# The second sample's projections and the turn of attended rows move into the middle of an attention step

## Chip, cores and metric

The kernel runs on one core of a Trainium2 chip. The metric is the device time of one execution in microseconds; 2851.96 us is the median of three executions of the kernel before (2850.18 to 2858.47).

## What is computed

Sixteen samples of 256 rows and 256 channels go through two transformer layers. Cut to what matters here, the second layer's attention is, for each sample:

```python
def _L1_attn_ref(hidden_states, W_attn, b_attn, W_proj, b_proj):
    qkv = hidden_states @ W_attn + b_attn
    q, k, v = jnp.split(qkv, 3, axis=-1)          # each to 32 heads of 8
    scores = jnp.einsum('bhqd,bhkd->bhqk', q, k) / jnp.sqrt(jnp.float32(D))
    scores = jnp.where(causal, scores, jnp.float32(MASKED_BIAS))
    scores = scores + alibi * m
    probs = jax.nn.softmax(scores, axis=-1)
    attn = jnp.einsum('bhqk,bhkd->bhqd', probs, v)
    return attn.transpose(0, 2, 1, 3).reshape(B, S, E) @ W_proj + b_proj

# in reference(), layer 1
h = _layernorm(x, axis=-1) * (1 + ca) + sa
x = x + ga * _L1_attn_ref(h, ...)
```

Around it stand the first layer (windowed attention with 16 query heads, a mixture of experts) and the second layer's gated feed-forward with a Walsh-Hadamard transform.

## The kernel before

All weights are kept in SBUF as two float16 parts (high and low), and every product of activations and weights is three matmuls (high by high, low by high, high by low: `mm3`, L734 to L736). A loop of 8 passes works on two samples at a time, s = 0 and 1. Within a pass one list, `ORDER`, fixes the order of the work on all engines: steps `at0` (first attention), `ff0` (experts), `at1` (second attention) and `ff1` (feed-forward), with other items placed between the steps by tables (`AFTER_AT1` for the steps of `at1`). Each engine's block walks the same list and issues its own part of each item, so an engine's queue is in program order, and semaphores join the engines.

The 32-head attention has 16 groups of 4 heads, 0 to 7 of sample 0 and 8 to 15 of sample 1, in steps u = 0 to 18. In step u:

- PE: first scores of group u (`seen_first`, L949, L951); turned maxima of group u - 1 (`turn_max`, L974); second scores of group u (`seen_second`, L961, L963); turned scores of group u - 1 (`turned_scores`, L991 to L999); attended values of group u - 3 (`attend1`, 36 matmuls of 9 columns by `mm3`).
- DVE: the maximum is added to the queries (`add_max`, L1492, from PSUM into qsm); in odd steps from 5 on the attended values of two groups are divided by their sums (`attended`, L1531, L1533); then the held items; the row maxima of group u in two reductions and their split into two float16 parts (`max1`, L1500, L1504, L1511, L1514); a third of the low part of the weights of group u - 2 (`p1_lo`, L1522).
- ACT: the high part of the weights of group u - 2 (L1176, two pieces), then the exponentials of group u - 1 (L1169).
- POOL: the other two thirds of the low part of group u - 2 (L1335).

The items placed between those steps: `lna`, `lnb`, `lnc`, `lnd` are a layer norm in four parts (statistics; normalised rows, L1621; transposes on PE, L748, with scale and shift on DVE, L1629, and the high part on ACT, L1241; the low part on DVE, L1637). `q1`, `k1`, `v1` are the projections of a sample: 14 matmuls on PE into PSUM bank 2 (`misc`), the high part on ACT (L1125) and the low part on DVE (L1372). `at` turns the attended rows (4 transposes, L748, then L1125 and L1372 into q1h and q1l), and `pj` is the output projection from them, with its residual on DVE (L1379, L1380). When the low parts of q1 and k1 are done, SP stores both to DRAM (L708, L711) and loads them back stacked as qst and kst (L721): the half for groups 8 to 11 once group 3's turned scores are done, the other after those of group 7. The first scores of step 8 wait for the first half.

On PE, ACT and POOL an item comes after the whole step. On DVE the kinds in `HELD_KINDS` are held over into the next step and stand there ahead of `max1`:

```python
HELD_KINDS = ("lnb", "lnd", "q1", "k1", "v1", "at")
HELD = {_w + 1: [_m for _m in _l if _m[0] in HELD_KINDS] for _w, _l in AFTER_AT1.items() if _w < 16}
```

The 16 transposes, projections and turns of a pass share bank 2 in the order of the list (`MISC`), each waiting until the one before is free.

## Time and profile before

| | us |
|---|---|
| median of three executions | 2851.96 |
| lowest, highest | 2850.18, 2858.47 |
| the profiled execution | 2855.7 |
| its span, first to last instruction | 2853.6 |
| PE busy | 2435.1 (85%) |
| DVE busy | 2223.3 (78%) |
| ACT busy | 1657.1 (58%) |
| POOL busy | 1522.1 (53%) |

The profile is of one execution. Its span is the time from the first to the last instruction, and 2.1 us lie around it. A matmul's end is modelled, so starts are the safer numbers; the mean granted clock of the execution is 0.958 of full speed.

### The profile page before, as it was taken

To read this page: it belongs to the slowest core of one execution; us is meant where nothing else is said; L and a number is where in the kernel's file an instruction comes from. 1 tells how busy PE (TensorE), PEld (TensorE's weight loads), DVE (VectorE), ACT (ScalarE), POOL (GpSimd) and SP (SyncE) were. 2 spreads that over 40 slices of the span, in tenths; PEclk is the share of its full clock that TensorE was granted. 3 is DMA by queue.
4 is the path that set the end of the run, shared out by engine and by line. 5 is a ranking of instruction groups with operands and counts; after the bars stand their busy time and mean duration, and the time that the engine had idled before them with its cause. 6 is when DMAs were issued, how large, how long until landed. Compare 5 with 4: busy or idle time off the path is not lost.

```text
span 2853.6 us, 71711 instructions
## 1 busy us (share of the span) xinstructions
PE 2435.1 (85%) x22617; PEld 1818.8 (64%) x22617; DVE 2223.3 (78%) x5896; ACT 1657.1 (58%) x5029; POOL 1522.1 (53%) x1932
## 2 busy tenths in 40 slices
PE   3698888888888988989889898898888888888987
PEld 2367665676655856667666676667665676655866
DVE  7787787878778796877878768787787877778686
ACT  3684457745477364863658545684457735477364
POOL 2583347834487244852458524684347833487244
PEclk7899999999999999999999999999999999999999
DMA  6100100001000100001000010000100001000110
GB/s 234 71 5 8 47 6 17 5 15 43 5 14 5 31 28 17 1 9 31 24 17 5 5 36 19 17 5 5 48 7 17 5 9 50 6 13 5 29 30 9
DMA packets 60843, 68.08 MB, mean 24 GB/s; under 512 B 6505, under 2 KB 53226, under 8 KB 60043
## 3 DMA queue, kind: packets, MB, share of 16 engines
q1 hardware_dynamic: 60430, 63.07, 7.1%
q8 instruction: 199, 3.26, 0.5%
q14 instruction: 214, 1.75, 0.2%
HBM read 46.20 MB, written 16.85 MB: 22 GB/s over the span
## 4 chain that ended last, share of the span: by engine, by line
PE 46%; DVE 21%; issue 13%; POOL 9%; ACT 6%; DVEq 1%; POOLq 0%; ACTq 0%
PE banks L734 11%; PE banks L736 11%; PE banks L735 11%; POOL arena L1286 5%; DVE small L1504 3%; PE banks L792 2%; ACT arena L1160 2%; PE banks L991 2%; ACT arena L1143 2%; POOL arena L1302 1%; DVE hf L1379 1%; PE banks L748 1%; DVE arena L1390 1%; DVE arena L1415 1%; DVE xs L1380 1%
## 5 line engine op out<-in xcount | busy, mean ns | idle before, releaser
L1344 POOL TENSOR_TENSOR farena<-farena 128x256 f16<-128x256 f32 x352 | 240.0, 685 | 497.5 <-ACT farena L1231 497.5
L1286 POOL TENSOR_SCALAR arena<-arena,small 128x128 f32<-128x128 f32 (+1 forms) x516 | 396.8, 780 | 97.3 <-DVE small L1430 97.2
L1335 POOL TENSOR_TENSOR arena<-arena 128x1024 f16<-128x1024 f32 x128 | 273.5, 2136 | 310.0 <-ACT arena L1176 309.8
L735 PE MATMUL banks<-htl,whi 128*128 128x256 f16 x1536 | 427.9, 279 | 0.0
L736 PE MATMUL banks<-hth,wlo 128*128 128x256 f16 x1536 | 427.7, 278 | 0.0
L734 PE MATMUL banks<-hth,whi 128*128 128x256 f16 x1536 | 427.3, 278 | 0.0
L1222 ACT ACTIVATE farena<-banks 128x256 f32<-128x256 f32 x352 | 134.7, 383 | 315.8 <-PE banks L736 261.6
L1302 POOL TENSOR_TENSOR arena<-arena 128x384 f32<-128x384 f32 x262 | 262.3, 1001 | 45.2 <-DVE arena L1403 45.2
L1169 ACT ACTIVATE arena<-banks 128x1536 f32<-128x1536 f32 x128 | 185.6, 1450 | 168.1 <-PE banks L999 167.9
L1160 ACT ACTIVATE arena<-arena,small 128x128 f32<-128x128 f32 (+1 forms) x516 | 279.2, 554 | 0.0
L734 PE MATMUL banks<-whi,hth 128*128 128x512 f16 (+2 forms) x652 | 224.4, 351 | 29.1 <-PEq L585 29.1
L1297 POOL TENSOR_TENSOR small<-small 128x3 f32<-128x3 f32 x262 | 231.1, 882 | 21.8
L1231 ACT ACTIVATE farena<-farena 128x256 f16<-128x256 f32 x352 | 145.6, 414 | 142.1 <-DVE farena L1465 133.2
L792 PE MATMUL banks<-con,arena 128*128 128x128 f32 x768 | 136.5, 287 | 105.9 <-POOL arena L1286 74.2
L736 PE MATMUL banks<-whi,htl 128*128 128x512 f16 (+2 forms) x652 | 224.8, 351 | 0.0
L735 PE MATMUL banks<-wlo,hth 128*128 128x512 f16 (+2 forms) x652 | 224.7, 351 | 0.0
L1134 ACT ACTIVATE arena<-banks 128x256 f16<-128x256 f32 (+1 forms) x256 | 126.6, 495 | 150.7 <-PE banks L792 150.7
L1143 ACT ACTIVATE arena<-banks 128x128 f32<-128x128 f32 x786 | 207.4, 283 | 0.0
L1176 ACT ACTIVATE arena<-arena 128x1024 f16<-128x1024 f32 (+1 forms) x256 | 201.2, 834 | 7.9
L1372 DVE SCALAR_TENSOR_TENSOR arena<-banks,arena 128x384 f16<-128x384 f32 x260 | 142.4, 548 | 80.4 <-ACT arena L1125 56.1
L762 PE MATMUL banks<-con,arena 128*128 128x128 f32 x780 | 139.7, 288 | 70.8 <-DVE arena L1372 54.2
L1474 DVE SCALAR_TENSOR_TENSOR farena<-farena,banks 128x256 f32<-128x256 f32 x352 | 145.9, 414 | 68.9 <-ACT farena L1222 66.5
(223 smaller groups left out, 8140.4 us busy)
## 6 DMA issues: line engine op xcount, KB each, us to landing
arena<-in_wall_dram SPq DMA_DIRECT2D x16, 730.0 KB, 6.3
gate<-gates_dram SPq DMA_DIRECT2D x32, 256.0 KB, 3.5
stacks<-vl SPq DMA_DIRECT2D x48, 128.0 KB, 2.9
qst<-stacks SPq DMA_DIRECT2D x128, 48.0 KB
kst<-stacks SPq DMA_DIRECT2D x128, 48.0 KB
xin<-in_x_dram SPq DMA_DIRECT2D x18, 256.0 KB, 2.7
stacks<-q1h SPq DMA_DIRECT2D x32, 128.0 KB, 2.4
out_dram<-xs SPq DMA_DIRECT2D x16, 256.0 KB, 2.6
```

The costliest lines, as they stand in the source:

```text
L734: nc.tensor.matmul(dst, lhs[0], rhs[0], start=start, stop=False, skip_group_check=skip)
L735: nc.tensor.matmul(dst, lhs[0], rhs[1], start=False, stop=False, skip_group_check=skip)
L736: return nc.tensor.matmul(dst, lhs[1], rhs[0], start=False, stop=stop, skip_group_check=skip)
L792: last = nc.tensor.transpose(bank[5][:, (2 * kt + k) * P:(2 * kt + k + 1) * P], smx[:, y, k, a:a + P], ident)
L1143: last = nc.scalar.activation(rb[:, t, k, :], bank[t][:, k * P:(k + 1) * P], ACT.Square, accum_out=ss[:, 3 * t + k:3 * t + k + 1])
L1160: nc.scalar.activation(a, a, ACT.Exp, bias=nb0[:, y, 2 * t + k:2 * t + k + 1], scale=rs0[:, e % 4, 3 * t + k:3 * t + k + 1], accum_out=sm0 ...
L1176: nc.scalar.activation(p1h[:, y, a:b], p1[:, y, a:b], ACT.Copy).then_inc(at_hi.handle, 1)
L1286: nc.gpsimd.tensor_scalar(a, a, ri0[:, y, 2 * t + k:2 * t + k + 1], None, ALU.mult).then_inc(p_norm.handle, 1)
L1297: nc.gpsimd.tensor_tensor(rs0[:, u % 4, k3], ms[:, k3], half[:, 0:3], ALU.pow)\
L1302: nc.gpsimd.tensor_tensor(a, a, b, ALU.add).then_inc(rope_sum.handle, 1)
L1335: nc.gpsimd.tensor_tensor(p1l[:, y, 0:1024], p1[:, y, 0:1024], p1h[:, y, 0:1024], ALU.subtract).then_inc(lo_pool.handle, 1)
L1344: nc.gpsimd.tensor_tensor(fl[:, z, :], fa[:, (n - 1) % 3, :], fh[:, z, :], ALU.subtract)\
```

## The change

A new table `MID_AT1` takes five items out of `AFTER_AT1` and puts them into the middle of a step. `lnc` of sample 1 (layer norm of the second attention) goes from after step 2 to the middle of step 3, `q1` from after 3 to 4, `k1` from after 4 to 5, `v1` from after 6 to 7, `at` of sample 0 from after 11 to 12. `lnd` goes from after step 2 to after step 3 (so on DVE it is held into step 4). The middle of a step is, on PE, between `seen_second` and `turned_scores`; on ACT, between the high parts and the exponentials; on POOL, ahead of its low part (where none of the five has work); on DVE, between `max1` and `p1_lo`. `q1`, `k1`, `v1` and `at` are no longer held.

```diff
-AFTER_AT1 = {1: [("lna", 2, 1), ("lnb", 2, 1)], 2: [("lnc", 2, 1), ("lnd", 2, 1)], 3: [("q1", 1)], 4: [("k1", 1)], 6: [("v1", 1)],
-             11: [("at", 0)], 12: [("pj", 0), ("lna", 3, 0)],
-             13: [("lnb", 3, 0)], 14: [("lnc", 3, 0), ("lnd", 3, 0)], 16: [("ff1", 0)], 17: [("ff1", 1)]}
+MID_AT1 = {3: [("lnc", 2, 1)], 4: [("q1", 1)], 5: [("k1", 1)], 7: [("v1", 1)], 12: [("at", 0)]}
+AFTER_AT1 = {1: [("lna", 2, 1), ("lnb", 2, 1)], 3: [("lnd", 2, 1)],12: [("pj", 0), ("lna", 3, 0)], 13: [("lnb", 3, 0)], 14: [("lnc", 3, 0), ("lnd", 3, 0)], 16: [("ff1", 0)], 17: [("ff1", 1)]}
...
-HELD_KINDS = ("lnb", "lnd", "q1", "k1", "v1", "at")
+HELD_KINDS = ("lnb", "lnd")
...
-    if _item[0] == "at0":
+    if _item[0] == "at1":
+        _uses = [_m for _m in MID_AT1.get(_item[1], []) if _m[0] in MISC_KINDS]
+    elif _item[0] == "at0":
...
                     if u < W1G:
                         seen_second(u)
+                    for item in MID_AT1.get(u, []):
+                        stage(item)
                     if 0 <= u - 1 < W1G:
                         turned_scores(u - 1)
...
                             p1_hi(u - 2)
+                        for mid in MID_AT1.get(u, []):
+                            stage(mid)
                         if 0 <= u - 1 < W1G:
                             exps1(u - 1)
...
                     elif kind == "at1":
+                        for mid in MID_AT1.get(item[1], []):
+                            stage(mid)
                         w = item[1] - 2
...
                     if u < W1G:
                         max1(u)
+                    for item in MID_AT1.get(u, []):
+                        stage(item)
                     if 0 <= u - 2 < W1G:
                         p1_lo(u - 2)
```

In the changed kernel all lines behind the tables have numbers higher by 1 to 9.

PE's queue before, around step 4: the end of the q1 projection (L736, L1078), then first scores, turned maxima, second scores and the start of the turned scores.

```order
L736 MATMUL banks<-hth,wlo 128x256
L1078 MATMUL banks<-ones,rows 128x256
...
L949 MATMUL banks<-tri,idb 128x512
L951 MATMUL banks<-kst,qst 128x512
...
L974 MATMUL banks<-idh,mcols 128x128 x2
...
L961 MATMUL banks<-kst,qst 128x512
L963 MATMUL banks<-tri,idb 128x2x128
...
L991 MATMUL banks<-qsm,kst 128x256 x2
```

PE's queue of the changed kernel at the same place: first scores (L950), turned maxima (L975), second scores (L962, L964), then q1 (L735 to L1081), then the turned scores (L992).

```order
L950 MATMUL banks<-tri,idb 128x512
L952 MATMUL banks<-kst,qst 128x512
...
L975 MATMUL banks<-idh,mcols 128x128 x2
...
L962 MATMUL banks<-kst,qst 128x512
L964 MATMUL banks<-tri,idb 128x2x128
...
L735 MATMUL banks<-hth,whi 128x256
L736 MATMUL banks<-htl,whi 128x256
L737 MATMUL banks<-hth,wlo 128x256
...
L1081 MATMUL banks<-ones,rows 128x256
...
L992 MATMUL banks<-qsm,kst 128x256 x2
```

The projection stood ahead of the first scores and stands now between the second scores and the turned scores of the same step.

DVE's queue before, step 12 of the attention: the addition (L1492), the low part of the turned attended rows (L1372), reductions (L1500, L1504), split (L1511, L1514), low part of the weights (L1522), the output projection's residual (L1379).

```order
L1492 TENSOR_TENSOR qsm<-banks,qst 128x256
...
L1372 SCALAR_TENSOR_TENSOR q1l<-banks,q1h 128x512
...
L1500 TENSOR_REDUCE small<-banks 128x4
...
L1504 TENSOR_REDUCE small<-banks 128x4
...
L1511 SCALAR_TENSOR_TENSOR mcols<-small,modt 128x8
...
L1514 SCALAR_TENSOR_TENSOR mcols<-small,mcols 128x8
...
L1522 TENSOR_TENSOR arena<-arena 128x512
...
L1379 TENSOR_TENSOR hf<-banks,gate 128x512
...
L1380 TENSOR_TENSOR xs<-hf,xs 128x512
```

DVE's queue of the changed kernel at the same place; the addition is L1499, the low part L1379, the split L1518 and L1521, the residual L1386.

```order
L1499 TENSOR_TENSOR qsm<-banks,qst 128x256
...
L1507 TENSOR_REDUCE small<-banks 128x4
...
L1511 TENSOR_REDUCE small<-banks 128x4
...
L1518 SCALAR_TENSOR_TENSOR mcols<-small,modt 128x8
...
L1521 SCALAR_TENSOR_TENSOR mcols<-small,mcols 128x8
...
L1379 SCALAR_TENSOR_TENSOR q1l<-banks,q1h 128x512
...
L1529 TENSOR_TENSOR arena<-arena 128x512
...
L1386 TENSOR_TENSOR hf<-banks,gate 128x512
...
L1387 TENSOR_TENSOR xs<-hf,xs 128x512
```

The low part of `at` stood ahead of the reductions and stands now behind the split; the queues of steps 4, 5 and 7 change in the same way for q1, k1 and v1.

## Rows read from the trace of the kernel before

**Rows 1.** The page's first part: busy time, share of the span, instructions.

```profile
PE 2435.1 (85%) x22617; PEld 1818.8 (64%) x22617; DVE 2223.3 (78%) x5896; ACT 1657.1 (58%) x5029; POOL 1522.1 (53%) x1932
```

**Rows 2.** The addition on DVE (L1492): idle time before it, times, by releaser.

```profile
  PE banks L974: 28.2, 22
```

**Rows 3.** Timeline of PE, steps 3 and 4 of pass 2: start, us, instruction.

```profile
673.93 0.37 PE L734 MATMUL banks<-hth,whi 128*128 128x256 f16 x1
...
675.58 0.38 PE L949 MATMUL banks<-tri,idb 128*128 128x512 bf16 x1
...
676.01 0.28 PE L974 MATMUL banks<-idh,mcols 128*128 128x128 f16 x2
...
676.97 0.39 PE L991 MATMUL banks<-qsm,kst 128*128 128x256 f16 x2
...
678.07 0.17 PE L734 MATMUL banks<-v1h,arena 128*128 128x9 f16 x1
...
678.99 0.27 PE L734 MATMUL banks<-hth,whi 128*128 128x256 f16 x1
```

**Rows 4.** Timeline of DVE, steps 3 to 8 of pass 2 (in brackets the idle time).

```profile
674.45 0.69 DVE L1522 TENSOR_TENSOR arena<-arena 128x512 f16<-128x512 f32 x1
676.41 0.42 DVE L1492 TENSOR_TENSOR qsm<-banks,qst 128x256 f16<-128x256 f32 x1 [1.27 <-PE banks L974]
676.76 0.68 DVE L1372 SCALAR_TENSOR_TENSOR q1l<-banks,q1h 128x512 f16<-128x512 f32 x1
...
681.34 0.42 DVE L1492 TENSOR_TENSOR qsm<-banks,qst 128x256 f16<-128x256 f32 x1 [0.85 <-PE banks L974]
...
685.55 0.42 DVE L1492 TENSOR_TENSOR qsm<-banks,qst 128x256 f16<-128x256 f32 x1
...
690.48 0.42 DVE L1492 TENSOR_TENSOR qsm<-banks,qst 128x256 f16<-128x256 f32 x1 [1.33 <-PE banks L974]
...
694.68 0.41 DVE L1492 TENSOR_TENSOR qsm<-banks,qst 128x256 f16<-128x256 f32 x1
```

**Rows 5.** Timelines of PE, POOL and DVE, steps 7 and 8 of pass 2.

```profile
691.03 0.39 PE L991 MATMUL banks<-qsm,kst 128*128 128x256 f16 x2
...
695.18 2.13 POOL L1335 TENSOR_TENSOR arena<-arena 128x1024 f16<-128x1024 f32 x1 [1.58 <-ACT arena L1176]
...
696.86 0.50 DVE L1511 SCALAR_TENSOR_TENSOR mcols<-small,modt 128x8 f16<-128x8 f32 x1
```

**Rows 6.** SP's queue, steps 5 to 7, and busy times from 692 us.

```profile
682.88 2.29 SPq L711 DMA_DIRECT2D stacks<-vl  x3
...
689.93 0.38 SPq L721 DMA_DIRECT2D kst<-stacks  x1
...
692.00:694.00 2.00, 1.63 (x43) 1.14 (x41) 1.93 (x4) 1.45 (x1) 1.60 (x1) 1.00 0.04 12
```

**Rows 7.** Timelines of PE and DVE, step 12 of pass 2.

```profile
712.49 0.27 PE L734 MATMUL banks<-whi,q1h 128*128 128x256 f16 x1
...
714.01 0.38 PE L949 MATMUL banks<-tri,idb 128*128 128x512 bf16 x1
...
713.08 0.20 DVE L1514 SCALAR_TENSOR_TENSOR mcols<-small,mcols 128x8 f16<-128x8 f32 x1
...
714.21 0.69 DVE L1379 TENSOR_TENSOR hf<-banks,gate 128x512 f32<-128x512 f32 x1 [0.26 <-PE banks L1104]
```

**Rows 8.** DVE and POOL, step 14 of pass 2, and L1621: shortest, median, longest ns.

```profile
721.33 2.54 DVE L1621 TENSOR_SCALAR xn<-xs,small 128x256 f32<-128x256 f32 x2
...
721.51 2.21 POOL L1335 TENSOR_TENSOR arena<-arena 128x1024 f16<-128x1024 f32 x1 [1.37 <-ACT arena L1176]
...
L1621 DVE TENSOR_SCALAR xn<-xs,small x96: 399/701/2273, 196.1 to 2811.7; 128x256 f32<-128x256 f32 x96
```

**Rows 9.** Busy times (PE, PEld, DVE, ACT, POOL), granted clock, DMA share, GB/s.

```profile
672.00:674.00 2.00, 2.00 (x44) 1.66 (x43) 1.97 (x3) 1.17 (x2) 1.95 (x1) 0.50 0.00 0
...
718.00:720.00 2.00, 2.00 (x45) 1.40 (x43) 1.97 (x3) 1.19 (x1) 2.00 (x2) 0.65 0.01 4
```

## Prediction

> **What bounds the kernel now.** I read the profile page's first part, then what the stage that the edit touches waits for, then the timelines of its engines in the second of the eight pairs. That page gives PE 85% and DVE 78% of a span of 2853.6 us [rows 1]: no engine is full, so what counts is which wait ends last in the stage that the edit touches. That stage is the 32-head attention, run once for each of the 8 pairs. In step u, group u has its maxima and group u - 1 its turned scores, in one chain: turned maxima on PE (L974), their addition on DVE (L1492), DVE's two reductions and the split of the maximum (L1500 to L1514), turned maxima again. Over the program the addition on DVE sat idle 28.2 us in 22 waits for L974 [rows 2], 3.5 us per pair: the most that an edit of this order can win there.
>
> The waits lie where a projection stands ahead of a step. The q1 projection starts at 673.93, and only then come the first scores (675.58) and L974 (676.01), while DVE had nothing more to do from 674.45 + 0.6 = 675.05; its addition starts at 676.41 after 1.27 us of idle time [rows 3, 4]. The same happens for k1 (0.85 us) and v1 (1.33 us) [rows 4].
>
> Durations that I use below, all from start to start [rows 3, 4]: first scores 0.43 (675.58 to 676.01); turned maxima to DVE's addition 0.40 (676.01 to 676.41); turned maxima and second scores 0.77 (I take it a little under the 0.96 between 676.01 and 676.97, in which PE also waited for the addition); turned scores 1.10 (676.97 to 678.07); attended values 0.92 (to 678.99); on DVE the addition 0.34 (676.41 to 676.76, rounded), a low part 0.6 (its 0.68 less the overlap with the next), addition to split 2.18 (694.68 to 696.86) [rows 4, 5]. A projection of 14 matmuls takes 1.52 (712.49 to 714.01) [rows 7]. So from the start of turned scores to the next turned maxima, with nothing between, 1.10 + 0.92 + 0.43 = 2.45.
>
> In steps without a projection another loop decides. POOL starts on its piece of a group's weights 4.15 us after that group's turned scores start (group 6: 691.03 to 695.18) and takes 2.13. DVE's small split L1511, whose inputs lie in SBUF, is held meanwhile: that of group 8 starts at 696.86 and ends at 697.36, just after POOL's 695.18 + 2.13 = 697.31 [rows 5]. So the turned scores of group w fix the split of group w + 2, and with it that group's turned scores: even and odd groups are two interleaved chains. The Trainium skill, SBUF — State Buffer, Who interferes with whom, says that a DVE operation with two SBUF inputs and a GpSimd operation that reads SBUF exclude each other for the whole instruction, and the first to start wins; the trace agrees: the 0.50 of L1511 ends 0.05 behind POOL's piece.
>
> **The change part by part.** Nothing is added or removed; five items move within the stage, on PE, DVE, ACT and POOL, where POOL's part of each is empty. SP's own list is unchanged; it only starts when the moved splits are done.
>
> *q1, k1, v1 on PE.* Worked out in the second pair.
> Step 4: without q1 in front, L974 of group 3 can start at 673.93 + 0.43 = 674.36, and the addition starts when DVE is free, 675.05 in place of 676.41: 1.35 earlier. q1 now needs DVE's low part of the activations (lnd, moved into step 4, 0.61), so it starts at 675.05 + 0.34 + 0.61 + 0.05 = 676.05, the turned scores at 677.6, and the next addition at 677.6 + 2.45 + 0.40 = 680.45 in place of 681.34: 0.9 earlier.
> Step 5: k1 stands behind L974 (680.05) and the second scores: 680.05 + 0.77 + 1.52 = 682.35 is the start of group 4's turned scores, and the next addition comes at 682.35 + 2.85 = 685.2 in place of 685.55: 0.35 earlier. PE has the same work in these steps in either order, so the 1.35 shrinks.
> Step 6: before, the turned scores of group 4 stood 0.55 behind the addition (as 691.03 behind 690.48), at 681.9 [rows 4, 5]; they are now 0.45 later. POOL then runs from 686.5 to 688.65, group 6's split ends at 688.95, its L974 starts there, and its addition at 689.35 in place of 690.48 [rows 4]: 1.1 earlier.
> Step 7: group 6's turned scores at 688.95 + 0.77 + 1.52 = 691.25, against 691.03 before [rows 5]: 0.2 **later**. The even chain is thus handed on 0.2 late, and the odd one (691.25 + 2.85 = 694.1 in place of 694.68) 0.6 early. So of 3.5 us of waits nearly nothing is kept: the projection now delays the turned scores, and through ACT and POOL the split of the group two further on.
>
> *lnc and lnd of the second sample.* DVE's scale and shift (hf) go from ahead of the addition in step 3 to behind the split of step 3, and lnd's 0.6 from step 3 to step 4; same work, same engines. I cost it at nothing: it is covered by PE's work at half clock there [rows 9]. Without that cover it costs at most DVE's low part of 0.6 per pair [rows 4], since the other half only changes places, and it wins as much if DVE has it free.
>
> *The stack transfers.* SP stores k1's parts when DVE has their low part: 682.88 before [rows 6], that is 681.34 + 0.34 + 0.6 and some 0.5 for the division of attended values + 0.1. The low part now stands behind the split of step 5, whose turn comes at 680.45 + 0.5 + 2.18 = 683.15 and which POOL holds (677.6 + 4.15 = 681.75, to 683.9), so the low part ends at 684.85: 2.0 later. The loads' last issue of the half that step 8 needs ended at 690.31, and the traffic was over by 692 (a DMA share of 0.04 from there) [rows 6]; shifted, they land between 692.3 and 694.0. Step 8's first scores want to start at 691.25 + 1.10 + 0.92 = 693.3. A wait of 0 to 0.7, I take 0.3, nearest to the traffic's end; it eats half of the odd chain's 0.6. At step 11 the odd chain is 0.3 early, the even one 0.2 late.
>
> *The turn of attended rows (at) in step 12.* On DVE the low part moves from ahead of the maxima to behind the split. The output projection (pj) on PE waits for it. Before, pj started at 712.49, as soon as attended values ended; the split of step 12 ended at 713.27 [rows 7]. Now the low part can only run at 713.27 to 713.95, pj at 714.0: **1.5 later**. DVE's residual L1379 waits for pj (714.0 + 1.52 + 0.2 = 715.7 in place of 714.21), and behind it in DVE's order stand the residual sum, the statistics and the addition of step 13. All of that is on the chain. Of the 0.3 kept, a part is lost as well, since group 12's split is on the even chain. I take 1.4 lost per pair; bounds 0.9 (0.6 gained and kept) and 1.7.
>
> *Step 14.* The normalisation L1621 starts at 721.33, POOL's piece at 721.51, and the second of the two instructions is held: 2.54 in all. The shortest of these instructions took 0.40, two 0.8 [rows 8], so 1.75 comes back in each pair where POOL starts 0.4 later relative to DVE. This happens where the turned scores of group 12 (step 13) fall into the half clock, which begins near there (mean 0.65 from 718 to 720) [rows 9] and which the shift of 1.4 moves them into. I take 3 of 8 pairs; bounds 0 and 8.
>
> **Sum.** 8 x 1.4 = 11.2, less 3 x 1.75 = 5.3: +6 us. The profiled execution took 2855.7 (span 2853.6 and 2.1 around it), 3.7 above the median of 2851.96; on the median the forecast is 2858. A measurement of this kernel can tell about 0.3%, 8.6 us, from no change.
>
> **The rivals.**
> *The output projection's wait is paid in full (slower).* Place: step 12, L734 of pj behind DVE's q1l. Price 1.4 to 1.7 per pair, 11 to 14 us, with nothing coming back in step 14: 2863 to 2866. For it: the pinned split [rows 7]; it decides from the point where fewer than 2 pairs get L1621 free. Against: POOL started only 0.18 behind L1621 [rows 8], so some 0.2 more flips it.
> *The half clock lasts longer (slower).* In step 3 PE runs at 0.50 of full speed [rows 9], after it sat idle for the activations. It rose again near 674, behind attended values and q1 without a gap. Now q1 waits for lnd, a gap of about 1 us. If the rise comes later, step 4's work (0.43 + 0.77 + 1.52 + 1.10 = 3.8) runs at 1.2 GHz in place of 2.4: up to 3.8 per pair, and in 3 pairs 11 us on top: 2869. The Trainium skill, TensorE: Matmul & The Clock Gate, What's actually happening, has the clock follow recent activity, which speaks against a change that spreads work out; that the clock fell after idle PE the trace shows, how the new gap counts it does not.
> *The waits go and stay gone (faster).* If POOL's piece doesn't hold the splits of groups 6 and 8 (a POOL start earlier by 0.3), 1.1 per pair stays and the stack lands in time; with 5 or more pairs freed in step 14, 8 x (1.1 - 1.4) - 5 x 1.75 = -11: 2841. Against: the additions of steps 8 to 11 follow POOL's release where I read them, the split of step 8 within 0.05 [rows 5].
> *It does nothing that shows.* The new wait in step 12 and the freed L1621 cancel (6 of 8 pairs): 8 x 1.4 - 6 x 1.75 = +1: 2853. This is the forecast's lower half.
>
> **How the numbers follow.** Forecast with its lower half (within 0.3%) 0.46; paid in full 0.27 and longer half clock 0.12, both slower, 0.39; faster 0.15. The likeliest value is 2858. The range reaches down to 2846 (most of the way to the faster case, its tail left out) and up to 2870 (both slower cases): about 2 in 10 outside. Alone, the likeliest case spans 2852 to 2860.
>
> **What would show it.** Right: no idle time of the addition behind L974 in the step of q1, less than 1 us in those of k1 and v1; group 6's turned scores no earlier than before, against the stage's start; PE idle for about 1 us ahead of pj, released by DVE's q1l, and L1379 waiting for pj some 1.2 us in place of 0.26; L1621 of step 14 short (0.8) in some pairs, 2.5 in others. Wrong: pj starting right behind the attended values (then the low part was not late), additions of steps 8 to 11 a microsecond early (then POOL doesn't hand the delay on), or first scores of step 8 waiting for a DMA by more than 0.7.

## The result, and the profile after

The changed kernel takes 2878.79 us, median of four executions (2874.66 to 2882.29), beside 2851.07 for the kernel before on the same chip: a ratio of 1.009 [1.0075, 1.0105], 27.7 us slower, outside the range of 2846 to 2870. The profiled execution took 2877.24 us, its span 2874.4. The first part of the page of the changed kernel:

```profile
PE 2432.7 (85%) x22617; PEld 1824.8 (63%) x22617; DVE 2246.9 (78%) x5896; ACT 1661.3 (58%) x5029; POOL 1522.4 (53%) x1932
```

The counts are those of [rows 1]. DVE is busy 23.6 us longer with the same instructions, so some of them were held: 23.3 us of it are the 128 small splits (L1511, now L1518). To place the loss I took, in every profiled execution, the start of DVE's addition of each group (L1499; 16 in each of 8 passes), and from it the time since group 0's addition, less the same in the kernel before. The means of the 8 passes, in us (negative is earlier than before):

| addition of group | 2 | 3 | 4 | 5 | 6 | 7 | 11 | 12 | 15 |
|---|---|---|---|---|---|---|---|---|---|
| forecast (worked out in pass 2) | 0 | -1.35 | -0.9 | -0.35 | -1.1 | -0.3 | -0.3 | +1.4 | +0.75 |
| changed kernel | +0.15 | -0.44 | +0.17 | +0.78 | +0.07 | +1.26 | +1.26 | +3.26 | +3.24 |
| its layer norm parts moved back (e8) | 0 | -1.36 | -1.61 | -1.00 | -1.70 | -0.50 | -0.36 | +1.16 | +1.50 |
| and the turn moved back as well (e9) | 0 | -1.35 | -1.45 | -0.84 | -1.54 | -0.04 | +0.12 | +0.13 | +0.09 |
| and k1's stores issued earlier (e15) | 0 | -1.38 | -1.64 | -1.03 | -1.74 | -1.17 | -0.71 | -0.71 | -0.74 |

The last entry of the second line, times 8, is 25.9 us; the time between the passes' last and first additions is 1885.9 us after and 1887.8 before. So the loss of the profiled executions lies in the attention stage, and against the forecast in two places: steps 3 and 4, and step 12. (The executions as a whole are 21.5 us apart in these two profiles and 27.7 by the medians.) In the timelines below the columns are start and duration in us, then engine and instruction.

**Steps 2 to 4.** Timeline of DVE, pass 2 of the changed kernel:

```profile
667.15 1.25 DVE L1518 SCALAR_TENSOR_TENSOR mcols<-small,modt 128x8 f16<-128x8 f32 x1
668.44 0.19 DVE L1521 SCALAR_TENSOR_TENSOR mcols<-small,mcols 128x8 f16<-128x8 f32 x1
...
669.23 0.42 DVE L1499 TENSOR_TENSOR qsm<-banks,qst 128x256 f16<-128x256 f32 x1
...
672.11 0.99 DVE L1638 TENSOR_SCALAR hf<-banks,mcol 128x256 f32<-128x256 f32 x2
...
674.70 0.42 DVE L1499 TENSOR_TENSOR qsm<-banks,qst 128x256 f16<-128x256 f32 x1 [1.00 <-PE banks L975]
675.04 0.68 DVE L1646 TENSOR_TENSOR htl<-hf,hth 128x512 f16<-128x512 f32 x1
```

Timelines of POOL, ACT and PE at the same place:

```profile
666.23 2.12 POOL L1342 TENSOR_TENSOR arena<-arena 128x1024 f16<-128x1024 f32 x1 [1.31 <-ACT arena L1179]
...
665.10 1.58 ACT L1179 ACTIVATE arena<-arena 128x1024 f16<-128x1024 f32 x2
673.14 0.63 ACT L1246 ACTIVATE hth<-hf 128x512 f16<-128x512 f32 x1 [6.46 <-DVE hf L1638]
...
670.16 1.06 PE L749 MATMUL banks<-con,xn 128*128 128x128 f32 x4
671.01 0.64 PE L992 MATMUL banks<-qsm,kst 128*128 128x256 f16 x2
...
675.87 0.27 PE L735 MATMUL banks<-hth,whi 128*128 128x256 f16 x1 [0.64 <-DVE htl L1646]
```

Three things are new here. First, the small split L1518 of group 2 takes 1.25 and ends at 668.40, just behind POOL's 666.23 + 2.12 = 668.35. It takes 1.25 in all eight passes, and 0.19 to 0.20 in the kernel before. The Trainium skill, SBUF — State Buffer, Who interferes with whom, says that a DVE instruction with two SBUF inputs contends with a GpSimd instruction that reads SBUF, and that the order of issue decides which of them blocks. By that rule, the trace agrees: POOL's piece started first, and 0.05 lies between the two ends. POOL's piece of that step started at 672.05 in the kernel before, behind ACT's copy of hth (its lines, in the same step of the kernel before, follow); now the copy stands in the middle of the step, and ACT's and POOL's pieces go ahead of it.

```profile
670.39 0.63 ACT L1241 ACTIVATE hth<-hf 128x512 f16<-128x512 f32 x1 [4.21 <-DVE hf L1629]
670.93 1.56 ACT L1176 ACTIVATE arena<-arena 128x1024 f16<-128x1024 f32 x2
...
672.05 2.13 POOL L1335 TENSOR_TENSOR arena<-arena 128x1024 f16<-128x1024 f32 x1 [5.93 <-ACT arena L1176]
...
670.82 0.60 PE L991 MATMUL banks<-qsm,kst 128*128 128x256 f16 x2 [0.32 <-DVE qsm L1492]
```

The held split takes back the 0.99 of the scale and shift (L1638) that no longer stand ahead of group 2's addition. Second, the four transposes (L749), which before stood ahead of step 3, are now between the addition and the turned scores and take 0.85 (670.16 to 671.01). Behind them the turned scores start 1.78 after the addition of group 2 (669.23 to 671.01). In the kernel before it was 0.54 (670.28 to 670.82). Third, q1 waits 0.64 for the low part L1646. The addition of group 3 still waits 1.00 for L975, in place of the 1.27 of [rows 4]. Over the program it waits 20.3 us in place of 28.2 [rows 2]:

```profile
  PE banks L975: 20.3, 23
```

**Step 8.** Its first scores wait for the stack; the line from the idle times ahead of L950 (total us, times), then the wait in the timeline of PE, pass 2:

```profile
  DMA kst<-stacks: 5.2, 8
```

```profile
693.86 0.39 PE L950 MATMUL banks<-tri,idb 128*128 128x512 bf16 x1 [0.68 <-DMA kst<-stacks]
```

From pass to pass the wait runs from 0.28 to 1.74 us.

**Step 12.** Timelines of PE and DVE, pass 2, and of DVE, pass 4:

```profile
713.83 0.27 PE L735 MATMUL banks<-whi,q1h 128*128 128x256 f16 x1 [0.98 <-DVE q1l L1379]
...
715.56 0.69 DVE L1386 TENSOR_TENSOR hf<-banks,gate 128x512 f32<-128x512 f32 x1 [1.27 <-PE banks L1107]
...
1406.35 0.69 DVE L1386 TENSOR_TENSOR hf<-banks,gate 128x512 f32<-128x512 f32 x1 [2.73 <-PE banks L1107]
```

Windows of pass 4 (busy times of PE, PEld, DVE, ACT, POOL, then the granted clock, DMA share, GB/s):

```profile
1401.00:1403.00 2.00, 0.83 (x33) 0.73 (x29) 1.93 (x5) 1.77 (x2) 1.07 (x1) 1.00 0.00 0
1403.00:1405.00 2.00, 1.83 (x9) 1.35 (x10) 0.62 (x2) 1.26 (x2) 0.00 (x0) 0.55 0.00 0
1405.00:1407.00 2.00, 2.00 (x12) 1.26 (x10) 0.65 (x1) 0.00 (x0) 0.00 (x0) 0.59 0.00 0
```

In pass 2 the output projection starts at 713.83 and the residual waits 1.27, where it waited 0.26 [rows 7]. In pass 4 the residual waits 2.73, and TensorE's granted clock under the projection is 0.55 and 0.59 of full speed: most of it at 1.2 GHz. PE had been busy 0.83 of the 2 us before. From group 11's addition to group 12's it took 6.88 before in every pass; after, 8.12 to 8.36 in five passes and 9.89 to 10.01 in three. PE sat idle ahead of the projection, until q1l was there, for 0.90 to 1.15 us in the five passes and for 1.25 to 1.40 in the three.

**Step 14.** The normalisation, now L1630, is still held in all eight passes, as in [rows 8]; DVE in pass 2:

```profile
722.69 2.54 DVE L1630 TENSOR_SCALAR xn<-xs,small 128x256 f32<-128x256 f32 x2
```

### The profile page after: what moved, and what is told of

Same layout as the page of the kernel before. It is cut to its first block, busy times and chain, and to the rows that moved or that the text cites. A ratio compares the mean times of both kernels' runs of the same rounds, so it can differ in the third digit from the quotient of the medians.

```text
span 2874.4 us, 71711 instructions
## 1 busy us (share of the span) xinstructions
PE 2432.7 (85%) x22617; PEld 1824.8 (63%) x22617; DVE 2246.9 (78%) x5896; ACT 1661.3 (58%) x5029; POOL 1522.4 (53%) x1932
## 3 DMA queue, kind: packets, MB, share of 16 engines
q8 instruction: 199, 3.26, 0.5%
## 4 chain that ended last, share of the span: by engine, by line
PE 42%; DVE 23%; issue 13%; POOL 8%; ACT 6%; DMA 1%; SPq 1%; DVEq 1%; POOLq 0%; ACTq 0%
PE banks L735 11%; PE banks L737 10%; PE banks L736 10%; POOL arena L1291 5%; DVE small L1511 4%; PE banks L793 2%; ACT arena L1163 2%; DVE mcols L1518 2%; ACT arena L1146 1%; PE banks L749 1%; POOL arena L1307 1%; DVE hf L1386 1%; DVE arena L1397 1%; DVE arena L1422 1%; DVE xs L1387 1%
## 5 line engine op out<-in xcount | busy, mean ns | idle before, releaser
L735 PE MATMUL banks<-hth,whi 128*128 128x256 f16 x1536 | 425.3, 277 | 5.2 <-DVE htl L1646 5.2
L736 PE MATMUL banks<-htl,whi 128*128 128x256 f16 x1536 | 425.9, 277 | 0.0
L735 PE MATMUL banks<-whi,hth 128*128 128x512 f16 (+2 forms) x652 | 225.4, 352 | 28.7 <-PEq L586 28.7
L736 PE MATMUL banks<-wlo,hth 128*128 128x512 f16 (+2 forms) x652 | 225.1, 352 | 0.0
L1379 DVE SCALAR_TENSOR_TENSOR arena<-banks,arena 128x384 f16<-128x384 f32 x260 | 142.4, 548 | 82.2 <-ACT arena L1128 57.4
```

Of the source, the lines that this page charges most:

```text
L735: nc.tensor.matmul(dst, lhs[0], rhs[0], start=start, stop=False, skip_group_check=skip)
L736: nc.tensor.matmul(dst, lhs[0], rhs[1], start=False, stop=False, skip_group_check=skip)
```

## The experiments

Medians and ratios are against the kernel before in the same series; "stage" is the sum over 8 passes from group 0's to group 15's addition of the profiled execution (585.8 before, 611.7 after). It is one execution, and the sum is no finer than some us: up to group 11 the order of work in e2, e10 and e16 is that of the kernel before, and the 8 passes take 405.2, 406.9 and 403.5 us to there, in place of 407.1. Against the medians the stage sums are off by up to 8 us. Where a diff moves table entries, `HELD_KINDS` holds those that are back in `AFTER_AT1`, as before.

### Parts of the change

**e1: everything but the turn.** The turn (at) and its low part are back in their old place.

```diff
-MID_AT1 = {3: [("lnc", 2, 1)], 4: [("q1", 1)], 5: [("k1", 1)], 7: [("v1", 1)], 12: [("at", 0)]}
+MID_AT1 = {3: [("lnc", 2, 1)], 4: [("q1", 1)], 5: [("k1", 1)], 7: [("v1", 1)]}   # at back after step 11
```

> The changed kernel with the turn of attended rows (at) put back after step 11 and held on DVE as before; lnc, lnd, q1, k1, v1 stay in their new places. Theory A (two separate losses: output projection late in step 12, 16 us over the 8 passes; projections and stack transfers, 10 us): about 2861 us, 10 above the kernel before, and the addition of group 12 again 6.9 us behind that of group 11. Theory B (the half clock in step 12 comes from the shift of the whole stage, not from the turn): some passes keep a long step 12, 2865 us or more.

2870.48, ratio 1.0059 [1.0045, 1.0074]; stage 595.9. The group 11 to 12 section fell back to 55.06 / 8 = 6.88. What is left, 17.7 us by the medians and 10.1 by the stage, can't come from the turn; I had expected 10. (The profiled execution was the fastest of the five, 2864.26.) Two of its passes have the normalisation of step 14 free.

**e2: the turn alone.**

```diff
+MID_AT1 = {12: [("at", 0)]}   # all else as in the kernel before
```

> The kernel before with only the turn of attended rows moved into the middle of step 12 on all engines. Theory A: 16 us above the kernel before, 2867 us, with the output projection idle about 1 us behind DVE's low part in every pass and at half clock in some. Theory B: only the 1.3 us per pass, 10 us, 2861 us, no half clock under the output projection.

2862.31, 1.0032 [1.0022, 1.0043]; stage 590.4. The section is 8.21 to 8.23 in each pass, 1.34 more than before, and the projection never meets the half clock: Theory B. In four passes L1631 (the normalisation of step 14) came free; timelines of DVE and POOL, pass 3:

```profile
1065.75 0.73 DVE L1631 TENSOR_SCALAR xn<-xs,small 128x256 f32<-128x256 f32 x2
...
1066.52 2.14 POOL L1343 TENSOR_TENSOR arena<-arena 128x1024 f16<-128x1024 f32 x1 [2.42 <-ACT arena L1180]
```

It ends at 1066.48, before POOL's next piece starts. So the recovery in step 14 exists, and the changed kernel misses it. By the medians 9.5 (this) and 17.7 (e1) make 27.2 of the 27.7, but the parts don't simply add: by the stage sums they are 4.6 and 10.1 of 25.9. The other 11.2 us come only when both are moved, 5.3 from group 11 to 12 (the half clock in three passes) and 5.9 behind group 12 (no pass with step 14 freed, where e1 has two and e2 four).

**e3: v1 alone.**

```diff
+MID_AT1 = {7: [("v1", 1)]}   # all else as in the kernel before
```

> The kernel before with only v1 moved from after step 6 into the middle of step 7. Theory C (from the changed kernel, the loss between the additions of groups 6 and 7, 9.5 us, is mostly the wait for the stack that k1 brings): no DMA wait here, 0 to 4 us above the kernel before or the same. Theory D (v1's place itself delays the turned scores, and the waits there are no longer hidden): 6 to 9 us above.

2850.88, 0.9987 [0.9974, 1.0001]; stage 583.7: no difference that can be told. Group 6's addition comes 1.42 earlier per pass (28.03 in place of 39.40 for the 8 sections from 5 to 6), 0.6 is gone by group 7's (38.41 in place of 33.64) and another 0.45 by group 11's (125.59 in place of 121.97): the gain of a step is given back, as forecast.

**e4: lnc, lnd and q1.**

```diff
+MID_AT1 = {3: [("lnc", 2, 1)], 4: [("q1", 1)]}   # lnd after step 3, k1 after step 4, v1 and at as before
```

> The kernel before with lnc into the middle of step 3, lnd after step 3 and q1 into the middle of step 4; k1, v1, at as before. The changed kernel's first part gained 3.5 us up to the addition of group 3. Theory C (the later losses are k1's and v1's): about 3 us faster, 2848. Theory D (POOL's hold of the split hands the delay of the turned scores on, whichever projection does it): the gain is gone by group 6, the same as before or up to 4 us slower.

2871.43, 1.0061 [1.0047, 1.0076]; stage 599.4, slower than either theory had it. This one doesn't isolate q1: with k1 left after step 4, both projections stand between group 3's and group 4's turned maxima, and that section is 56.93 / 8 = 7.12 in place of 4.93. So neither theory is tested by it.

**e8: the layer norm parts back.**

```diff
-MID_AT1 = {3: [("lnc", 2, 1)], 4: [("q1", 1)], 5: [("k1", 1)], 7: [("v1", 1)], 12: [("at", 0)]}
+MID_AT1 = {4: [("q1", 1)], 5: [("k1", 1)], 7: [("v1", 1)], 12: [("at", 0)]}   # lnc and lnd after step 2
```

> The changed kernel with lnc and lnd of the second sample back after step 2, where they were; q1, k1, v1, at in their new places. Theory G (the layer norm's move, which the prediction costed at nothing, makes the turned scores of group 2 wait for the transposes and lets POOL hold the split of group 2, 0.9 us per pass, and makes q1 wait for lnd): 7 to 12 us less than the changed kernel, 2867 to 2872, and group 3's addition about 16 us behind group 0's in place of 16.9. Theory H (the loss of the projections lies behind group 3, and comes back whatever starts earlier): 0 to 3 us less.

2869.67, 1.0055 [1.0043, 1.0067]; stage 597.7, 13.9 below the changed kernel's. The table at the top shows where: group 3's addition is 0.92 earlier than in the changed kernel, those of groups 4 to 7 are 1.76 to 1.78 earlier. In pass 2 none of the three things is there: the split is 0.19, the turned scores of group 2 follow the addition without transposes, and q1 starts without a wait. Timelines of DVE and PE:

```profile
666.70 0.19 DVE L1519 SCALAR_TENSOR_TENSOR mcols<-small,modt 128x8 f16<-128x8 f32 x1
...
673.41 0.42 DVE L1500 TENSOR_TENSOR qsm<-banks,qst 128x256 f16<-128x256 f32 x1
...
669.17 0.61 PE L993 MATMUL banks<-qsm,kst 128*128 128x256 f16 x2 [0.31 <-DVE qsm L1500]
...
673.64 0.27 PE L736 MATMUL banks<-hth,whi 128*128 128x256 f16 x1
```

**e9: the projections alone** (q1, k1, v1 moved).

```diff
+MID_AT1 = {4: [("q1", 1)], 5: [("k1", 1)], 7: [("v1", 1)]}   # lnc, lnd after step 2, at after step 11
```

> The kernel before with only q1, k1 and v1 moved into the middle of steps 4, 5 and 7. Theory G: 7 to 12 us less than the kernel without the at move (2870), 2858 to 2863. Theory H: 2867 to 2870.

2851.92, 0.9991 [0.9982, 1.0]; stage 586.5: better than both theories. The waits for L974 that the change was meant to remove are nearly gone (0 to 0.14 us ahead of group 3's addition, none ahead of group 6's), and nearly nothing is won. The largest item against it is the stack (rows on the first scores, L951):

```profile
  DMA kst<-stacks: 7.5, 8
```

In pass 7 the section from group 3 to 4 takes 5.94, in the others 4.59 to 4.79. There the half clock of step 3 reached into step 4, under q1 (windows, columns as above):

```profile
2381.00:2383.00 2.00, 2.00 (x10) 1.14 (x8) 1.57 (x4) 1.43 (x2) 1.01 (x1) 0.50 0.00 0
```

**e11: e9 with lnd alone moved.**

```diff
+AFTER_AT1 = {..., 2: [("lnc", 2, 1)], 3: [("lnd", 2, 1)], 11: [("at", 0)], ...   # MID_AT1 as in e9
```

> The kernel before with q1, k1, v1 in the middle of steps 4, 5 and 7 (2852, the same as before) and in addition only lnd, DVE's low part of the layer norm, one step later (step 4, ahead of the maxima); lnc stays after step 2. Theory M (of the layer norm's cost of some 14 us, lnd's place is half: q1 then waits for it): 4 to 8 us above, 2856 to 2860, all of it between the additions of groups 3 and 4. Theory N (it is lnc: the transposes ahead of the turned scores, and POOL's hold): 0 to 2 us above.

2863.23, 1.0035 [1.0023, 1.0048]; stage 594.0. lnd alone costs 7.5 us in the stage sum (594.0 - 586.5) and some 12 by the ratios, more than the 4 to 8 expected. All of it is step 4, where q1 waits for the low part: 9.8 us more than in e9 from group 3 to 4, of which the other sections give 2.3 back. In seven passes the section takes 5.53, as in the changed kernel, in place of the 4.83 that is the mean of e9. In the eighth, pass 2, it took 9.73. The low part itself was held there by POOL, PE sat idle 2.43 us for it, and q1 and the turned scores behind that ran at half clock. Timelines of DVE and POOL, then windows:

```profile
668.05 1.78 DVE L1519 SCALAR_TENSOR_TENSOR mcols<-small,modt 128x8 f16<-128x8 f32 x1
...
671.00 2.34 DVE L1647 TENSOR_TENSOR htl<-hf,hth 128x512 f16<-128x512 f32 x1
...
667.64 2.14 POOL L1343 TENSOR_TENSOR arena<-arena 128x1024 f16<-128x1024 f32 x1 [5.94 <-ACT arena L1180]
670.67 2.12 POOL L1343 TENSOR_TENSOR arena<-arena 128x1024 f16<-128x1024 f32 x1 [0.88 <-ACT arena L1180]
```

```profile
671.00:673.00 2.00, 0.05 (x1) 0.00 (x0) 2.00 (x2) 0.11 (x1) 1.79 (x1) 0.91 0.00 0
673.00:675.00 2.00, 1.52 (x8) 1.12 (x9) 2.00 (x3) 0.00 (x0) 0.00 (x0) 0.50 0.00 0
```

This run also parts lnd from lnc. Here group 2's split takes 0.19 to 0.20, as before, and group 3's addition is 1.39 early; in the changed kernel, where lnc is moved too, they are 1.25 and 0.44. So lnc costs about 0.95 per pass, up to group 3's addition, and lnd about 0.85 behind it (5.53 in place of 4.68 in e8).

**e13: v1 into step 9 in place of 7.**

```diff
+MID_AT1 = {9: [("v1", 1)]}   # all else as in the kernel before
```

> The kernel before with only v1 moved, to the middle of step 9, where DVE has its division and PE most room. v1 in step 7 took 1.4 us per pass from step 7 and gave back 0.6 and 0.45 behind it. Theory D (turned scores late by a projection hand it on through POOL): in step 9 the odd groups' turned scores are late by about 1.1, and of the 1.4 gained at most a half stays: 2848 to 2851. Theory O (step 9 has 0.6 us of free time on PE): 1.0 us per pass stays, 2843 to 2846.

2863.96, 1.0027 [1.0012, 1.0042]; stage 589.4. Group 6's addition is 1.42 earlier, as in e3, but steps 8 to 11 take 16.67 per pass in place of 15.25: all of it is given back, 0.7 more is lost by group 7's addition, and the stage is 3.6 longer. I had thought that a projection would cost least there; it did not, and both theories missed. With v1 gone from in front of it, step 8 comes to its first scores before the stack has landed, with waits of 0.35 to 1.82 us (L951, then windows of pass 2; the wait ended at 694.40):

```profile
  DMA kst<-stacks: 9.8, 8
```

```profile
694.00:696.00 2.00, 1.60 (x6) 0.78 (x7) 0.30 (x2) 1.02 (x2) 1.42 (x1) 0.52 0.00 0
```

In pass 2 step 8 then runs at the half clock. In the two passes with the shortest waits (0.35 and 0.40) steps 8 to 11 still take 16.36 and 16.37, 1.1 more than before; what v1 itself costs in step 9 was not looked at further.

### Step 12

**e10: only DVE's low part of the turn is moved.** PE's transposes and ACT's high part stay where they were.

```diff
+HELD[12] = []
+MID_DVE = {12: [("at", 0)]}
...
                         max1(u)
+                    for item in MID_DVE.get(u, []):
+                        stage(item)
```

> The kernel before with only DVE's low part of at moved from ahead of the maxima to behind the split of step 12; PE's transposes and ACT's high part stay after step 11. Theory I (DVE's place makes the output projection late): 8 to 11 us above the kernel before, as the move of the whole of at (9.5). Theory J (PE's transposes between the scores make the loss): the same as before.

2872.28, 1.0056 [1.0043, 1.0069]; stage 601.2. The section from 11 to 12 is 8.79 to 8.93 in seven passes and 9.94 in one: more than with the whole turn moved (8.22), and nearly twice the 8 to 11 us expected. PE sits idle 1.45 to 1.47 us ahead of the projection here, 1.0 in e2, and the projection runs in part at the half clock. The place of one 0.69 us instruction on DVE makes the loss. DVE's residual and windows, pass 2:

```profile
720.30 0.69 DVE L1389 TENSOR_TENSOR hf<-banks,gate 128x512 f32<-128x512 f32 x1 [1.59 <-PE banks L1110]
```

```profile
716.00:718.00 2.00, 0.81 (x32) 0.71 (x29) 1.93 (x4) 1.79 (x2) 1.15 (x1) 1.00 0.00 0
718.00:720.00 2.00, 1.74 (x14) 1.52 (x15) 0.71 (x2) 1.24 (x2) 0.00 (x0) 0.87 0.00 0
720.00:722.00 2.00, 2.00 (x9) 0.97 (x7) 1.63 (x3) 0.00 (x0) 0.00 (x0) 0.50 0.00 0
```

The clock falls while the projection runs (0.87) and stays down behind it (0.50), here after a 2 us stretch in which PE was busy 0.81.

**e12: PE is kept busy in the gap.** Four matmuls of 128x512 whose result nobody reads stand ahead of the output projection of sample 0, behind group 12's first reduction (`wait(a_max, 25)`), in the time in which PE waits for the low part.

```diff
+                        if item[1] == 0:
+                            wait(a_max, 25)
+                            for _ in range(4):
+                                nc.tensor.matmul(seen_n0, idb[:, :], tri[:, 0, :]..., start=True, stop=True)
                         misc_begin(item)
```

> The changed kernel with 4 matmuls of 128x512 added on PE ahead of the output projection, while it waits for DVE; their result in bank 3 is overwritten by the next first scores. 0.9 us of work in a wait of 1.0 us. Theory K (the long step 12 of 3 passes, 9.9 us in place of 8.2, comes of PE falling to half clock in that wait): step 12 takes 8.2 to 8.3 in nearly all passes, 4 to 6 us less than the changed kernel, 2873 to 2875. Theory L (the idle time further back or the place of the execution in time decides): some passes still long; with PE at half clock the added matmuls cost 0.9 us more, so the same as the changed kernel or above it.

2873.54, 1.0069 [1.0052, 1.0085], 5 us less than the changed kernel by the medians; the two intervals overlap, and the section is the firmer number: 4.3 us less over the 8 passes. It is 8.13 to 8.55 in all of them, so the three slow ones are gone, though PE has more to do. Windows of this kernel's pass 4, in which the projection came just ahead of the residual at 1409.94, which waited 1.27 for it, as in the changed kernel's pass 2:

```profile
1405.00:1407.00 2.00, 2.00 (x48) 1.74 (x47) 1.97 (x3) 1.64 (x3) 2.00 (x1) 1.00 0.00 0
1407.00:1409.00 2.00, 1.63 (x12) 0.93 (x11) 1.63 (x4) 1.89 (x3) 0.10 (x1) 1.00 0.00 0
1409.00:1411.00 2.00, 2.00 (x17) 1.26 (x14) 1.03 (x2) 0.40 (x1) 0.00 (x0) 1.00 0.00 0
```

So the half clock came from PE's lull ahead of the projection. The Trainium skill, TensorE: Matmul & The Clock Gate, What's actually happening, has the clock follow how busy PE has been; by that rule, the trace agrees (0.55 behind the lull, 1.00 with the filler). The length of that wait alone does not decide it: in e8 PE waits for q1l 0.90 to 1.40 us, as in the changed kernel, and the projection runs at full clock in all eight passes.

### The stack

**e7: the changed kernel without the load of sample 2's first half** (groups 8 to 11 work on old data).

```diff
+                                    if s == 1 and c == 0:
+                                        sp.sem_inc(ld_stack[c].handle, 16)
+                                        continue
```

> The changed kernel, but for the second sample the first half of the stack (qst and kst for groups 8 to 11) is not loaded; the queue counts the semaphore up in place of the 8 transfers, so those groups compute with the first sample's values. In the changed kernel PE sat idle 5.2 us in 8 waits for that transfer, 0.65 per pass, ahead of step 8. Theory E (that wait is on the chain): 5 us less than the changed kernel, 2873 to 2874, and group 7's addition 0.65 earlier behind group 6's. Theory F (another wait ends just behind it): 0 to 2 us less.

2886.76, 1.0119 [1.0104, 1.0134]; stage 615.0: slower than with the load, by 8 us in the medians (the intervals just touch) and 3.3 in the stage. I had not expected that. The wait went (from group 6 to 7 4.58 in place of 5.39), but 7 to 11 took 15.65 in place of 15.25, and 11 to 12 9.55, because the output projection now met the half clock, wholly in four passes (9.88 to 10.09) and in part in the others (8.98 to 9.33). PE waited 1.41 to 1.42 us for q1l in all eight. Where the other 4 to 5 us of the medians lie is open. Windows of pass 2:

```profile
717.00:719.00 2.00, 1.88 (x10) 1.38 (x11) 0.58 (x1) 1.14 (x2) 0.00 (x0) 0.59 0.00 0
719.00:721.00 2.00, 2.00 (x10) 1.16 (x9) 0.87 (x2) 0.00 (x0) 0.00 (x0) 0.55 0.00 0
```

A wait of 5 us cannot be priced by taking it out as long as step 12 stands on the edge of the half clock.

**e14: the same on e9**, whose step 12 is not on that edge. The same load is left out.

> The kernel before with only q1, k1, v1 moved (2852), and for the second sample the first half of the stack not loaded (groups 8 to 11 then compute with the first sample's values), so that no step 8 waits for it. Theory E (the stack's wait is on the chain when nothing behind gives it back; the rise of the changed kernel without the load came of the half clock in step 12, which is not there now): the addition of group 7 about 4.6 behind group 6's in place of 5.7, 0.4 behind it given back, some 5 us less, 2846 to 2848. Theory F: the same as with the load.

2844.48, 0.997 [0.9957, 0.9982]; stage 579.8, 6.8 below e9: here the stack's wait shows at about its price (7.5 us of waits in e9).

**e15: e9 with k1's stores earlier.** Nothing is left out. SP issues both stores of k1's high part as soon as ACT has made it, and the third behind DVE's low part.

```diff
-                        sp.wait_ge(misc_free.handle, misc_free.count(i, MISC[("k1", s)]))
-                        for k, tile in enumerate((k1h, k1l, k1h)):
-                            sp.dma_start(stacks[s, 1, :, k], tile).then_inc(st_stack.handle, 16)
+                        sp.wait_ge(misc_hi.handle, misc_hi.count(i, MISC_HI[("k1", s)]))
+                        for k in (0, 2):
+                            sp.dma_start(stacks[s, 1, :, k], k1h).then_inc(st_stack.handle, 16)
+                        sp.wait_ge(misc_free.handle, misc_free.count(i, MISC[("k1", s)]))
+                        sp.dma_start(stacks[s, 1, :, 1], k1l).then_inc(st_stack.handle, 16)
```

> The kernel before with q1, k1, v1 in the middle of steps 4, 5 and 7, and SP's queue changed: both stores of k1's high part are issued as soon as ACT has made it, and only the third store waits for DVE's low part. All work is done. Two issues of 0.6 us go ahead of the low part, so the loads start some 1.2 us earlier than with the moved projections alone, more than the 0.65 to 0.8 us that step 8 waited. Theory E (the stack's wait is all that kept the moved projections from paying): group 7's addition 4.6 behind group 6's, 2844 to 2847, as without the load. Theory P (the gain without the load came of the missing traffic and issues, not of the wait): 2850 to 2853.

2843.7, 0.9975 [0.9966, 0.9985]; stage 579.9. This version beats both kernels: 0.25% faster than the one before, and 35 us below the changed kernel's median. Against e9 it is 6.6 us less in the stage and 4.6 by the ratios. SP's queue (L713 and L715 are k1's stores, L725 the first load) and the first scores' waits:

```profile
678.29 1.16 SPq L713 DMA_DIRECT2D stacks<-vl  x2
679.91 1.16 SPq L715 DMA_DIRECT2D stacks<-vl  x1
682.98 0.30 SPq L725 DMA_DIRECT2D qst<-stacks  x1
```

```profile
  DMA kst<-stacks: 0.6, 2
```

In the changed kernel the three stores of k1 go together, when the low part behind the held split is done, and the first load follows 4.0 after their start. In e15 only one store is left then, and the load follows 3.1 after it. SP's queue in the changed kernel:

```profile
684.57 2.07 SPq L712 DMA_DIRECT2D stacks<-vl  x3
688.61 0.30 SPq L722 DMA_DIRECT2D qst<-stacks  x1
```

**e16: the same edit on the kernel before.**

> The kernel before with the same change of SP's queue alone; the projections stay ahead of their steps. No step waited for a load there. Theory E: the same as the kernel before. Theory P, or another wait for the stack that the profile hides: 3 us or more faster.

2851.94, 1.0001 [0.999, 1.0011]. Earlier stores alone do nothing that can be told, since step 8 did not wait before. The gain of e15 belongs to the two edits together.

## Why the prediction was wrong

It said +6 us; the stage sums show +25.9. It gave slower 0.39 and faster 0.15, but its largest chance (0.46) stood on no change that can be told, and four sizes were off. One of its own signs failed at once: it named "no idle time of the addition behind L974 in the step of q1", and the changed kernel has 0.82 to 1.25 us there. With the layer norm parts back (e8, e9) it is at most 0.14. By the table at the top:

- **The step that failed: "lnc and lnd of the second sample. I cost it at nothing", with at most 0.6 per pair.** By e8 against the changed kernel it costs 1.7 per pass (13.9 us of stage). I called it the same work under the cover of PE's half clock. But PE's order changed too: the transposes went from ahead of step 3 into the middle of it, between addition and turned scores; without ACT's copy ahead of it (6.46 idle, then hth at 673.14) ACT's and POOL's pieces of group 1 came earlier, onto the split of group 2; and lnd's low part came to stand ahead of q1. I had counted only the last of these, in the times of step 4: q1 1.00 behind group 3's addition, where it started 1.17 behind (674.70 to 675.87), and 5.4 from group 3's addition to group 4's, where it took 5.53. e11 has the same 5.53 with lnc in its old place. Against the forecast, group 3's addition is 0.9 late (0.15 at group 2, the rest behind the turned scores, which started 1.2 later after the addition, 0.85 of that for the transposes), and 1.2 by group 6. The forecast of the projections without it was good to 0.01 at group 3 (-1.36 and -1.35 in e8 and e9 for -1.35) and too cautious by 0.4 to 0.7 at groups 4 to 6, about the 0.61 of lnd's low part that I had put ahead of q1.
- **The stack transfers.** "A wait of 0 to 0.7, I take 0.3": 0.65 per pass (5.2 / 8), 2.8 us more, with 1.74 in one pass; in e9 0.94, past my upper end. With the first item this makes (1.26 + 0.3) x 8 = 12.5 us at group 11.
- **The turn.** Forecast 1.7 from group 11 to 12 (1.5 for the late projection and 0.2 of the kept 0.3), measured 1.2 to 1.5 in five passes: the mechanism and its size were right there, with PE idle 0.98 ahead of pj released by q1l, the residual waiting 1.27. In three passes the projection ran at half clock, +3.1. In the sum (2.0 - 1.7) x 8 = 2.4 us. My second rival had the half clock, but in step 4; it came at the new gap that I had worked out myself in step 12, where the section then takes 1.7 more. In step 4 it came in one pass each of e9 and e11, and not in the changed kernel.
- **Step 14.** "I take 3 of 8 pairs": none. e2 had four and e1 two, so it can come. In the six free passes POOL's piece starts 0.45 to 0.77 us behind the normalisation, in the held ones at most 0.39. In the changed kernel it starts 0.16 to 0.24 behind it in all eight, as in the kernel before (0.17 to 0.24): the later turned scores of group 12, which were to bring the 0.4, did not. 5.3 us.

12.5 + 2.4 + 5.3 = 20, and 6 + 20 = 26. What was forecast and found: that POOL's piece holds group 6's split (1.22 at 687.24) and that moving the turn makes pj wait. That nearly nothing of the 3.5 us of waits per pass is kept fits e9 (0.9991), but there the wait for the stack takes what is left. In e15, where the stack lands in time, 0.7 stays at the odd groups, near the forecast's 0.6, and 0.5 at the even ones (8 and 10), which the forecast had 0.2 late. That POOL's hold hands the delay to the second group on was read from the timelines, and no run took the hold away.

Left open: why the half clock meets pj in three passes of the changed kernel, in all of e7 and in none of e2 and e8. How lnc's loss divides between transposes and held split was not separated. The price of the layer norm parts is 9.4 us (e1 less e9) to 13.9 (the changed kernel less e8) by stage sums and 9 to 19 by the medians of the same pairs, so its last few us are uncertain: e8 and e9 are the same program up to step 11, and their sums to there differ by 3.8 us. The changed kernel with earlier stores and e15 with a different place for v1 were not tried.

## What to carry to other kernels

Moving an item within a fixed order moves every engine's part of it, and "the same work, covered" is a claim on each engine: go through PE, ACT, POOL and DVE one by one and ask what now stands between a result and the one that waits for it. When a wait disappears, follow its time to the next shared thing, here DVE's split held by POOL's piece, and then a transfer; the edit paid only when the stores were issued as early as their data allowed. Before a projection is made to wait for a late operand, look at how idle PE was just ahead of it, since the gap may also halve the clock.

## What the runs showed of the hardware that was not expected

- A DVE instruction of 0.19 us took up to 1.25 in the changed kernel (1.78 in e11), and one of 0.69 took 2.34 in e11, when POOL's 2.12 us piece had started first.
- Taking out a wait on a transfer made the kernel 8 us slower (e7). Some of that is the half clock: 9.55 in place of 8.88 per pass from group 11 to 12, 5.4 us, less the 2.1 gained up to group 11.
- Four matmuls without use made it 5 us faster (e12), since the 1.5 us of real ones behind them then ran at full clock in all passes.
- e8 and e9 run the same code up to step 11, yet their sums to there differ by 3.8 us in 407; one pass of e9 took 5.94 from group 3 to 4, with the half clock still granted under q1 (0.50), and the others 4.59 to 4.79. Waits for the stack of 1.8 to 1.95 us came in two passes of e9 and one of e8, 0.3 to 0.8 in the others.
